# Cross-attention and expert kernel: up matmuls one unit further ahead, a seven-step root, and work moved between and within the engines

### Which function is being tuned?

```python
def reference(x, ctx_1024, wq, wk, wv, wproj, gate_w, gate_bias, eg, eu, ed, sg, su, sd):   # names shortened
    # x: 8 x 128 x 128, ctx_1024: 8 x 77 x 128; all float32
    q, k, v = layernorm(x) @ wq.T, ctx_1024 @ wk.T, ctx_1024 @ wv.T
    q, k, v = [t.reshape(b, 16, -1, 8) for t in (q, k, v)]           # 16 heads of 8, a plain reshape
    scores = jnp.einsum('bhqd,bhkd->bhqk', q, k) / jnp.sqrt(8.0)
    attn = softmax(jnp.where(causal_mask, -jnp.inf, scores))
    x = x + jnp.einsum('bhqk,bhkd->bhqd', attn, v).reshape(b, s, 128) @ wproj.T
    h = layernorm(x).reshape(-1, 128)
    # gate: sigmoid(h @ gate_w.T) over 32 experts in 4 groups; 2 groups, then 8 experts are kept,
    # and their weights are normalised and scaled by 2.5
    topk_idx, topk_w = gate(h, gate_w, gate_bias)
    outs = einsum('eti,ehi->eth', silu(h @ eg) * (h @ eu), ed)       # every expert, inner size 64
    final = (take_along_axis(outs, topk_idx) * topk_w[:, :, None]).sum(1)
    return x + final + (silu(h @ sg.T) * (h @ su.T)) @ sd.T          # and a shared expert, inner size 128
```

### What does the change do?

The up matmuls are issued one unit earlier, with five buffers for the products in place of four, and the filler matmuls ahead of the turning of `w2` are one in place of three. The four parts of `weights_high` that are made within attention stand at steps 11 to 14 in place of 8 to 11. In the last attention step, six steps of the gate follow in place of two. The three Newton iterations of the inverse root become one of them and one of higher order. ScalarE takes from VectorE the two copies of the turned values of the first half and the scaling of `wat[:, 3]`; its pass over the magnitudes of the second weight block stands ahead of the first exponential in place of behind the second. The product of gate weights and factor goes to a PSUM tile in place of SBUF.

```diff
@@ -38,6 +38,7 @@
 RSCALE = 16384.0
 WSCALE = 16384.0
 SCALE = float(HD) ** -0.5
+ROOT_3_8 = 0.375 ** 0.5
 LN4096 = 8.317766166719343
 VC = 2 * HD + 1
 QUAD = 32
@@ -47,7 +48,7 @@
 RING = 6
 HEADROOM = 16384.0
 PEAK = 256
-LAG = 2
+LAG = 3
 OSUM = 2 * CB * CH * VC


@@ -287,11 +288,11 @@

-        WHIGH = {8: 0, 9: 1, 10: 2, 11: 3}
+        WHIGH = {11: 0, 12: 1, 13: 2, 14: 3}
         LAST_SHIFT = NT - 4
         WAIT_FOR_ROWS = 3
-        AFTER_DIVIDE = {NT - 2: 3, NT - 1: 2}
-        WAIT_FOR_W2 = 3
+        AFTER_DIVIDE = {NT - 2: 3, NT - 1: 6}
+        WAIT_FOR_W2 = 1
         WPEAKS = 6
         FIRST = last_piece("v") + 1
         FILL = {0: FIRST, 1: FIRST + 1, 2: FIRST + 2, 3: FIRST + 3, 4: "v0", 5: "v1"}
@@ -522,14 +523,20 @@
                 act.dma_start(KZ[QUAD * g:QUAD * (g + 1), 0, g, :], KF[QUAD * g:QUAD * (g + 1), 0, :]).then_inc(k_quads[0], 16)
             for i in range(9, 13):
                 high_half(i)
+            magnitudes(1, s_eu)
             act.wait_ge(consts_set, 1)
             act.wait_ge(escale_ready, 1)
+            nc.scalar.mul(wat[:, 3], wat[:, 3], vback[:, 0:1]).then_inc(proj_scaled, 1)
             exps(0)
             for i in range(13, FIRST):
                 high_half(i)
             rows_copied(1)
             exps(1)
-            magnitudes(1, s_eu)
+            for k in range(2):
+                act.wait_ge(vT_psum, k + 1)
+                nc.scalar.copy(values_turned_to(0, k),
+                               ps[0:SKV, (7, 6)[k], :].rearrange("p (h g e) -> p h g e", h=CHUNKS, g=GROUPS))\
+                    .then_inc(v_ready, 1)
             for t in range(NT):
                 if t + 2 < NT:
                     exps(t + 2)
@@ -598,10 +605,18 @@

                 yield from after(nc.vector.tensor_scalar(guess, var.bitcast(I32), 1, None, ALU.logical_shift_right))
                 yield from after(nc.vector.tensor_scalar(y.bitcast(I32), guess, -1.0, 1597463007.0, ALU.mult, ALU.add))
-                for _ in range(3):
-                    yield from after(nc.vector.tensor_tensor(t, var, y, ALU.mult))
-                    yield from after(nc.vector.scalar_tensor_tensor(out=t, in0=t, scalar=-0.5, in1=y, op0=ALU.mult, op1=ALU.mult))
-                    yield from after(nc.vector.scalar_tensor_tensor(out=y, in0=t, scalar=1.5, in1=y, op0=ALU.add, op1=ALU.mult))
+                yield from after(nc.vector.tensor_tensor(t, var, y, ALU.mult))
+                yield from after(nc.vector.scalar_tensor_tensor(out=t, in0=t, scalar=-0.5, in1=y, op0=ALU.mult, op1=ALU.mult))
+                yield from after(nc.vector.scalar_tensor_tensor(out=y, in0=t, scalar=1.5, in1=y, op0=ALU.add, op1=ALU.mult))
+                yield from after(nc.vector.scalar_tensor_tensor(out=t, in0=var, scalar=ROOT_3_8, in1=y, op0=ALU.mult, op1=ALU.mult))
+                other = t
+                if small:
+                    other = lnt[:, 0:n]
+                    nc.vector.tensor_tensor(other, t, y, ALU.mult)
+                yield from after(nc.vector.tensor_tensor(t, t, y, ALU.mult))
+                yield from after(nc.vector.scalar_tensor_tensor(out=t, in0=t, scalar=-1.25 / ROOT_3_8, in1=other,
+                                                                op0=ALU.add, op1=ALU.mult))
+                yield from after(nc.vector.scalar_tensor_tensor(out=y, in0=t, scalar=1.875, in1=y, op0=ALU.add, op1=ALU.mult))

             def normalise_row(dst, src, r):
                 return nc.vector.tensor_scalar(dst, src, mv[:, r, 0:1], lny[:, r:r + 1], ALU.subtract, ALU.mult)
@@ -723,8 +738,8 @@
                     v.wait_ge(w2T_psum, hf)
                 factor = wsum.unsqueeze(2).broadcast_to([P, RL, NE])
                 nc.vector.tensor_tensor(w2[:, :, 0], wgt[:, :, :], factor, ALU.mult)
-                yield from after(nc.vector.tensor_tensor(wgt[:, :, :], wgt[:, :, :], factor, ALU.mult))
-                nc.vector.tensor_tensor(w2[:, :, 1], wgt[:, :, :], w2[:, :, 0], ALU.subtract).then_inc(w2_ready, 1)
+                yield from after(nc.vector.tensor_tensor(chosen, wgt[:, :, :], factor, ALU.mult))
+                nc.vector.tensor_tensor(w2[:, :, 1], chosen, w2[:, :, 0], ALU.subtract).then_inc(w2_ready, 1)


             now = [0]
@@ -831,8 +846,6 @@
                 nc.vector.tensor_scalar(vback[:, :], bound[:, 2:3], 1.0 / HEADROOM, None, ALU.mult)
                 yield from after(nc.vector.tensor_scalar(escale[:, :], bound[:, 0:1], bound[:, 1:2], SCALE / HEADROOM, ALU.mult, ALU.mult))
                 nc.vector.tensor_scalar(escale[:, :], escale[:, :], 1.0 / HEADROOM, None, ALU.mult).then_inc(escale_ready, 1)
-                yield
-                nc.vector.tensor_scalar(wat[:, 3], wat[:, 3], vback[:, 0:1], None, ALU.mult).then_inc(proj_scaled, 1)
                 yield

             def filled(at):
@@ -864,8 +877,6 @@
             for i in range(14, FIRST):
                 low_half(i)
             all_of(shift(2))
-            for k in range(2):
-                values_copied(0, k)
             stage = post(0)
             for t in range(NT):
                 if t == LAST_SHIFT:
```

### What did one profiled run look like?

One profiled execution on the slowest core, in us unless ns is written; L12 is line 12 of the kernel. 1 busy time (PEld: TensorE's weight loads), 2 busy tenths in 40 slices (PEclk: granted clock), 3 DMA queues, 4 the chain that ended last, 5 costly groups with the idle time before them and its releaser, 6 DMA issues.

```text
span 173.0 us, 4334 instructions
## 1 busy us (share of the span) xinstructions
PE 150.0 (87%) x1718; PEld 112.1 (65%) x1718; DVE 123.2 (71%) x327; ACT 93.7 (54%) x153; POOL 64.5 (37%) x87
## 2 busy tenths in 40 slices
PE   0199895989997898567989999999999999999992
PEld 0178683768895778546556776676766667766671
DVE  0438899997999997828795885668995566555661
ACT  2446374778877699855955355893234322333210
POOL 8300028575777778982292445340000000000000
PEclk9999999999999999999999999999999999999999
DMA  5990041033240013000120000000000200000002
GB/s 148 299 370 7 0 123 32 0 59 96 74 138 2 4 62 65 0 0 6 61 61 4 0 0 0 0 6 2 0 0 4 61 0 0 4 0 0 0 0 61
DMA packets 5539, 7.56 MB, mean 44 GB/s; under 512 B 2992, under 2 KB 3504, under 8 KB 5264
## 3 DMA queue, kind: packets, MB, share of 16 engines
q1 hardware_dynamic: 4752, 6.22, 12.1%
q10 hardware_dynamic: 768, 1.07, 2.4%
HBM read 5.61 MB, written 1.05 MB: 39 GB/s over the span
## 4 chain that ended last, share of the span: by engine, by line
PE 53%; ACT 4%; DVE 4%; issue 1%
PE ps L1192 18%; PE ps L1165 8%; PE ps L1167 8%; PE ps L1166 8%; PE ps L1177 4%; PE ps L1043 2%; ACT PT L542 1%; PE ps L1070 1%; PE ps L1090 1%; ACT xn L445 1%; PE ps L980 1%; PE ps L1080 1%; DVE stats L586 1%; PE ps L1058 0%; DVE x L741 0%
## 5 line engine op out<-in xcount | busy, mean ns | idle before, releaser
L554 ACT ACTIVATE sg<-ps,winv 128x512 f32<-128x512 f32 x34 | 23.3, 686 | 40.7 <-PE ps L1167 40.6
L910 DVE SCALAR_TENSOR_TENSOR h<-ps,wroute,sg 128x512 f32<-128x512 f32 x32 | 23.9, 748 | 22.5 <-ACT sg L554 22.5
L1192 PEld LDWEIGHTS ps<-eds,hw 128*128 128x128 f32 x256 | 33.3, 192 | 5.6 <-DVE hw L919 1.7
L1192 PE MATMUL ps<-eds,hw 128*128 128x128 f32 x256 | 34.2, 276 | 0.2 <-DVE hw L919 0.2
L1165 PE MATMUL ps<-xh,wh 128*128 128x512 f16 x68 | 25.8, 379 | 0.0
L1166 PE MATMUL ps<-xl,wh 128*128 128x512 f16 x68 | 25.8, 379 | 0.0
L1167 PE MATMUL ps<-xh,wl 128*128 128x512 f16 x68 | 25.8, 379 | 0.0
L919 DVE TENSOR_TENSOR hw<-h,ps 128x512 f32<-128x512 f32 x32 | 21.6, 678 | 1.3 <-PE ps L1177 1.3
L415 POOL TENSOR_TENSOR Pl<-P,Ph 128x616 f16<-128x616 f32 x16 | 21.7, 1358 | 1.3
L542 ACT COPY PT<-ps 77x1024 f32<-77x1024 f32 x16 | 16.1, 1006 | 6.3 <-PE ps L1043 6.3
L400 POOL TENSOR_TENSOR egu<-egu,wfac 128x256 f32<-128x256 f32 x17 | 10.5, 616 | 18.8 <-ACT wh L435 18.3
(11 more groups left out here) (148 smaller groups left out, 244.0 us busy)
## 6 DMA issues: line engine op xcount, KB each, us to landing
egu<-eg SPq DMA_DIRECT2D x1, 1088.0 KB, 7.6
egu<-eu SPq DMA_DIRECT2D x1, 1088.0 KB, 9.6
eds<-ed SPq DMA_DIRECT2D x3, 256.0 KB, 2.5
x_sb<-x SPq DMA_DIRECT2D x4, 128.0 KB, 5.4
od<-On SPq DMA_DIRECT2D x2, 256.0 KB, 2.0
CT<-od SPq DMA_DIRECT2D x2, 256.0 KB
KZ<-KF SPq DMA_DIRECT2D x6, 77.0 KB, 2.2
sel<-csel SPq DMA_DIRECT2D x1, 384.0 KB, 5.2
```

The costliest lines, as they stand in the source:

```text
L554: nc.scalar.activation(sg[:, n % 2], ps[:, n % 2, :], ACT.Silu, scale=winv[:, 0:1]).then_inc(silu_ready, 1)
L910: return nc.vector.scalar_tensor_tensor(out=h1[:, m % (LAG + 2)], in0=ps[:, 2 + m % 2, :], scalar=back, in1=sg[:, m % 2], op0=ALU.mult, op ...
L1192: last = mm(ps[:, MISC if hf and r >= RL // 2 else 6, P * r:P * (r + 1)], h[:, P * r:P * (r + 1)], eds[:, at], start=(at == 0 and r in (0, ...
```

### How long did it take before?

| | us |
|---|---|
| median of 3 runs | 174.54 (173.48 to 175.09) |
| profiled execution, its own time | 174.81 |
| its span in the profile | 173.0 |
| PE busy | 150.0 (87%) |
| DVE busy | 123.2 (71%) |
| ACT busy | 93.7 (54%) |
| POOL busy | 64.5 (37%) |

### What did the forecast say?

From the first up matmul on, TensorE was taken to bound the kernel. The terms 0.8 + 0.5 + 0.4 + 1.0 = 2.7 us, taken from 174.5, gave 171.8 us, between 170.4 and 173.6.

### Did it help?

The kernel now needs 0.68% less time.

| | us |
|---|---|
| before, median of 20 runs | 174.50 |
| changed, median of 20 runs | 173.38 |
| ratio, with its 95% interval | 0.9932 (0.9908 to 0.9955) |

The change makes the kernel 0.68% faster, 1.2 us, where 2.7 us were forecast. The profile of the changed kernel shown here is one of an execution of 173.45 us, and all ratios leave out executions such as that of its first profile, 175.56 us, in which TensorE's granted clock was at half, 1.2 GHz, from 72 to 85 us.

What follows compares the result with a forecast made beforehand.

Steps and rivals of the forecast that it cites:

- The largest term: Head of the units: two filler matmuls fewer give 1.0 us, one more up standing in their place as necessary work.
- one more product and four early gate steps cancel: Ahead of the gate weights: one more product, about 0.75 us, offset by four gate steps moved into VectorE's 0.87 us gap.
- The shorter root: On the way to the second normalisation: two dependent Newton steps fewer, of 0.20 us each, give 0.4 us.
- The value copies and the magnitudes on ScalarE: Early on: magnitudes fill ScalarE's gap before the first exponential, value copies leave VectorE; 0.8 of 1.28 us counted.
- The later weight splits: End of attention: high parts of the weights, 0.70 us each, leave the chain, three into ScalarE gaps; 0.5 us counted.

### Why was the prediction right in direction and wrong in size?

The forecast was 171.8 us, 2.7 less than before; measured were 173.38, 1.2 less. The direction was right. The largest term, 1.0 us for two filler matmuls fewer, was eaten by waits that the prediction had put at nothing, and a second term was ten times too large.

**The main cause.** TensorE now stands still for 1.75 us in the third unit's up matmuls, until VectorE's first product is done; in the kernel before it stood for 0.10 us there. That is the 1.65 us by which the stretch from the first up to the first down grew beyond its one more up. Up matmuls write to two buffers in turn, so the third up needs the first product to have read its result, and the fourth up the second. The table has, for the traces taken at the full clock there, the starts of the two products after ScalarE's last copy of a turned tile in attention, and the time for which TensorE stands still ahead of the matmuls that need them (from one start to the next, less the 0.21 us of a matmul), all in us.

| kernel | first product | second product | stands in third up | in fourth up |
|---|---|---|---|---|
| before | 3.16 | 5.29 | 0.10 | 0 |
| before, with the lead, one filler and six gate steps | 4.11 | 5.38 | 1.05 | 0 |
| changed | 4.82 | 6.09 | 1.75 | 0 |
| changed, two gate steps again | 3.15 | 5.28 | 0.10 | 0.83 |
| changed, weight splits early again | 3.98 | 5.26 | 0.93 | 0 |
| changed, both put back | 3.15 | 5.29 | 0.10 | 0.83 |

Three things that the change does meet there:

- Four gate steps were pulled ahead of the last division and the first product. They take 1.8 us and VectorE's gap there was 0.87, so the first product comes 0.83 us later (3.98 against 3.15); the second does not, because the steps would have stood ahead of it anyway. With this edit alone the kernel before became 0.6% slower (ratio 1.0058, 1.0001 to 1.0114).
- Later weight splits bring two GpSimd instructions beside the gate steps, and the delay brings a third step beside another; the three steps of VectorE take 0.85 us longer. With two gate steps the gap takes this up (it shrinks from 1.01 to 0.35 us), with six there is no gap left, and both products come 0.83 us later.
- The fourth up now stands ahead of the first down product and needs the second product at once. Before, the down product (0.89 us) covered that wait. With gate steps and splits both put back and the lead kept, 0.83 us of standing stay, in the fourth up.

So VectorE's gap can take up either the four gate steps or GpSimd's delays, not both. Putting back either one shortens the way from the copy of attention step 13 to the end by 0.75 us (98.71 to 97.97 or 97.93), and putting back both gives no more (97.94).

**The step that failed.** The prediction held that with two fillers fewer 1.0 us is won if the gate weights do not come later, and that one more product and four early gate steps cancel. It asked only after the gate weights. They came early enough: ready at 87.01 us, turned at 89.72, so 2.7 us of slack, and 1.1 us of slack even without the early steps. The price was paid by another reader of the same engine, the first product, which TensorE wants at 83.3 us and gets at 85.0. The fillers themselves gave what was counted (3.74 to 2.71 us from the first down to the turning of the gate weights, 1.03), and from there to the end it takes 1.39 us less, where the up that now stands earlier took 1.30. Not all of this need be the lead's: set into the kernel before with its gate steps, it shortened that last stretch by 0.96 us only, and what gives the rest is open.

The lead is worth 1.29 us where the third up waits anyway (98.71 us from the copy of step 13 to the end, against 100.00 in the changed kernel without the lead), and nothing when set into the kernel before together with its gate steps (ratio 1.0009, 0.9962 to 1.0056). With gate steps and splits put back, its balance by the rows is 1.03 and 1.39 less 1.30 and 0.83, or 0.29 us, and less if a part of the 1.39 is not its own: even without the two other moves the term of 1.0 us would have been too large, for the wait on the second product. The lead in the kernel before without the early gate steps was not run.

**The other terms.** The shorter root was counted as 0.4 us on the way to the second normalisation and gives 0.39. The value copies and the magnitudes on ScalarE were counted as 0.8, although the prediction had the copies only half a microsecond sooner; the stretch from the second exponential to the first copy is 0.54 shorter, the same in every kernel with this part. The later weight splits were counted as 0.5 and give 0.05 within attention: with the splits back at steps 8 to 11, copies 8 to 13 take 11.39 us in place of 11.33. A step with a split takes 2.28 to 2.30 us from copy to copy, and one without it 2.25, because TensorE's turning (1.07 us) and ScalarE's copy (1.02 us), one behind the other in the chain of waits, make up 2.25 us with 0.16 us between them. The prediction read that the splits stood in the chain, and not what stood right behind them. At the head of the units the same edit costs what the gap does not cover. So it was mis-sized twice.

**The sum by rows**, from the second exponential to the last addition: 0.54 before the first copy, 0.16 in attention, 0.39 by the root, 1.03 and 1.39 by the lead and what goes with it, less 1.30 for its up placed earlier and 1.65 of waiting, is 0.56 us. The rest up to the measured 1.2 us must lie ahead of that, where profiles of one code differ by 0.5 us and more. From 12 us to the second exponential the four profiles with the old root take 20.41 us in the mean and the six with the new one 19.99; this would be 0.42 of the rest, perhaps by the shorter root in the head, which the prediction did not count; single profiles overlap, and it is not shown.

**The hold between VectorE and GpSimd.** The Trainium skill, in SBUF — State Buffer (section "🔬 SBUF: two separate sides"), says that the two share a pair of ports under an exclusive lock, taken by a VectorE instruction with two SBUF inputs against a GpSimd instruction that reads SBUF, and that the later one stands still for the whole of the other. The trace agrees: in the changed kernel two gate steps of 0.17 and 0.18 us, both inputs in SBUF (L693 and L699), start inside a GpSimd instruction, take 0.47 and 0.55 us and end 0.03 to 0.04 us after it. It also agrees on the other side: in the changed kernel the last step of the gate weights reads one input from PSUM and takes 0.29 us beside GpSimd's L401; the same step in the kernel before, with both inputs in SBUF, took 0.64 us beside GpSimd's L403. Which of the two starts first matters: with the lead set into the kernel before, that step has both inputs in SBUF too, but starts 0.06 us ahead of GpSimd's instruction; it takes 0.29 us, and GpSimd's 0.70 in place of 0.61. In the kernel before and in the changed one, VectorE's step and GpSimd's instruction:

```profile
88.88 0.64 DVE L727 TENSOR_TENSOR w<-wgt,w 128x128 f16<-128x128 f32 x1
```

```profile
88.70 0.67 POOL L403 TENSOR_TENSOR wl<-egu,wh 128x256 f16<-128x256 f32 x1
```

```profile
86.72 0.29 DVE L742 TENSOR_TENSOR w<-ps,w 128x128 f16<-128x128 f32 x1
```

```profile
86.51 0.61 POOL L401 TENSOR_TENSOR egu<-egu,wfac 128x256 f32<-128x256 f32 x1 [0.52 <-ACT wh L436]
```

No run changed the place of these operands alone, so for them the mechanism is read from the traces, not tried.

### What carries over to other kernels?

A gap on a helper engine can be filled once, and only up to its length: here 1.8 us of steps went into 0.87 us. Before work is moved into it, list everything that the engine does next and who waits for it, not only the result that the move is for; and count two moves that lean on the same gap together. Where a deeper lead of one matmul over another takes away a covering matmul, ask what that one covered. And where an instruction stands in the chain, look for the next shortest chain behind it before its time is counted as won: here it was 0.03 to 0.05 us shorter.

### What did the runs show of the hardware?

The head of the kernel differs between profiles although its first matmuls are the same. These are one-microsecond windows of the projections' line (columns: window, length, TensorE busy with its count, weight loads with their count, granted clock, DMA share, GB/s), in the kernel before and in the first profile of the changed one:

```profile
12.00:13.00 1.00, 1.00 (x20) 0.76 (x24) 1.00 0.61 200
14.00:15.00 1.00, 1.00 (x40) 0.92 (x36) 1.00 0.00 0
```

```profile
10.00:11.00 1.00, 0.80 (x20) 0.40 (x12) 1.00 1.00 418
12.00:13.00 1.00, 1.00 (x40) 0.98 (x32) 1.00 0.46 134
```

The same matmuls go at 20 and then at 40 in a microsecond, and the doubling comes by 12 us in one and after 13 us in the other, while the row of the granted clock stands at 1.00 throughout. The 104 projections that begin at 11.92 us in the one and at 11.04 in the other take 4.38 and 3.61 us. In three kernels whose head is the same code, the first exponential starts at 27.52, 27.77 and 28.71 us, which differ by more than the terms of the forecast. Absolute times of two single profiles can therefore not be subtracted: at copy 13 the changed kernel's first profile is 2.4 us ahead of the kernel before and its second 1.5, while the distances of its two profiles from the first up to the first down, to the gate weights turned and to the last addition agree to 0.1 us.
